# Fewer turns ahead of the grams, and layer 1 of the first half ahead of the last chunk

## The diff under test

Turns 5 and 6 leave the early steps: turn 5 stands behind the first unit of chunk 4, turn 6 behind the first unit of chunk 5. The last early step is now the last pick. Layer 1 of samples 0 to 127 moves from behind chunk 7 to behind chunk 6, on TensorE, ScalarE and VectorE, and turns 7 and 8 with their copies stand behind it, ahead of chunk 7. The nine pieces of weights, which waited for gathers 14, 16, ... 30, wait for gathers 12, 13, ... 20.

```diff
+LAYERS_BEHIND = 6
-TURNS_AFTER = (0, 2, 1, 2, 1, 1)
+TURNS_AFTER = (0, 2, 1, 1, 1, 0)
-PIECE_GATHERS = 2
+FIRST_PIECE_GATHER = 12
 # SyncE
             for i, (to, of, loaded) in enumerate(pieces):
-                sp.wait_ge(gathered[len(plan) - PIECE_GATHERS * (len(pieces) - i)], 16)
+                sp.wait_ge(gathered[FIRST_PIECE_GATHER + i], 16)
                 sp.dma_start(to, of).then_inc(loaded, 16)
 # TensorE, grams(c)
-                    if u == c * chunk_units:
+                    if u == c * chunk_units and c != LAYERS_BEHIND:
                         for step in steps_before(c + 1):
                             fill(step)
 # TensorE, the order of the whole
             for c in range(chunks):
                 grams(c)
-            first_half_layer1()
+                if c == LAYERS_BEHIND:
+                    first_half_layer1()
+                    for step in steps_before(c + 1):
+                        fill(step)
             second_half_dense(2)
             second_half_dense(3)
             first_half_layer2()
 # ScalarE (VectorE likewise, with m = 1, 3 and no copies of turns)
                     copy_gram(act, nc.scalar.copy, u, (0, 1)).then_inc(gram_act, 1)
-                    if u == c * chunk_units:
+                    if u == c * chunk_units and c != LAYERS_BEHIND:
                         for step in steps_before(c + 1):
                             empty(act, nc.scalar.copy, step).then_inc(emptied_act, 1)
-            act.wait_ge(weights_loaded, weight_loads * 16)
-            for m in range(0, m1, 2):
-                relu1(0, m)
+                if c == LAYERS_BEHIND:
+                    act.wait_ge(weights_loaded, weight_loads * 16)
+                    for m in range(0, m1, 2):
+                        relu1(0, m)
+                    for step in steps_before(c + 1):
+                        empty(act, nc.scalar.copy, step).then_inc(emptied_act, 1)
```

More of the change, by code:

```diff
@@ L745, in _ @@
                     copy_gram(dve, nc.vector.tensor_copy, u, (2, 3)).then_inc(gram_dve, 1)
-            dve.wait_ge(weights_loaded, weight_loads * 16)
-            for m in range(1, m1, 2):
-                relu1(0, m)
+                if c == LAYERS_BEHIND:
+                    dve.wait_ge(weights_loaded, weight_loads * 16)
+                    for m in range(1, m1, 2):
+                        relu1(0, m)
             relu2(0)
```

## The program it belongs to

```python
e = jnp.stack([tbl_0[ids[:, 0]], ..., tbl_25[ids[:, 25]]], axis=1)   # 2048 x 26 x 128
sd = jnp.einsum('bfd,bd->bf', e, dense)
ss = jnp.einsum('bfd,bgd->bfg', e, e)
pairs = ss[:, iu, ju]                                                  # i < j
h = jnp.concatenate([dense, sd, pairs, dense], axis=1)                 # 2048 x 607
h = jnp.maximum(h @ W_top1 + b_top1, 0.0)                              # 512
h = jnp.maximum(h @ W_top2 + b_top2, 0.0)                              # 256
y = h @ W_top3
```

## Where the time went without the edit

| what | value |
|---|---|
| time, median of 3 runs | 86.34 us (85.23 to 86.53) |
| profiled execution, its own time | 86.08 us |
| its span, core 0 (slowest) | 84.3 us, granted TensorE clock 0.980 |
| fastest core, core 4 | 80.0 us, clock 1.000 |
| TensorE matmuls, core 0 | busy 77.0 us, 91% of the span |
| ScalarE / VectorE, core 0 | 30.1 us (36%) / 34.8 us (41%) |
| TensorE's wait for a gather at L457, core 0 | 2.6 us, once |
| same wait, core 1 and core 3 | 1.3 us, once each |
| last pick of 20 matmuls, core 0 and core 4 | 6.13 us and 4.32 us |
| ScalarE copies of turn banks (L622), core 0 | 7, mean 938 ns |

### Profiler output for the unedited kernel

The page is one execution under the profiler, slowest core; times in us unless marked ns, Lnnn a source line. Parts: engine busy times, 40 slices in busy tenths (PEclk is TensorE's granted clock), DMA queues, the critical chain, the costliest instruction groups (busy, mean ns, idle before and its releaser), DMA issues.

```text
span 84.3 us, 1276 instructions; the slowest of 8 cores (80.0 to 84.3 us)
## 1 busy us (share of the span) xinstructions
PE 77.0 (91%) x454; PEld 68.5 (81%) x454; DVE 34.8 (41%) x92; ACT 30.1 (36%) x61; POOL 38.0 (45%) x73
## 2 busy tenths in 40 slices
PE   1989999999999999999993399999999979999981
PEld 1867788888888888888882387899999969998960
DVE  1689996495297000000001100238878735212131
ACT  4590000500291053002932220177878867111110
POOL 4588888878767847777044275850000000000000
PEclk9999999999999999999999965999999999999999
DMA  0999317476685786668498332432213116520000
GB/s 20 195 301 257 119 31 266 86 263 134 222 191 211 221 180 193 196 136 293 116 272 216 120 99 64 93 93 93 60 43 101 57 34 153 105 40 0 0 0 0
DMA packets 9044, 11.11 MB, mean 132 GB/s; under 512 B 5636, under 2 KB 6639, under 8 KB 9038
## 3 DMA queue, kind: packets, MB, share of 16 engines
q1 hardware_dynamic: 7870, 8.91, 34.8%
q0 software_dynamic: 1024, 2.10, 13.6%
q10 hardware_dynamic: 144, 0.03, 0.2%
HBM read 10.17 MB, written 0.87 MB: 131 GB/s over the span
## 4 chain that ended last, share of the span: by engine, by line
PE 39%; DMA 28%; POOL 22%; issue 7%; ACT 2%; DVE 0%
DMA rows<-gather_table,idx 25%; POOL rows L406 17%; PE gram_ps L481 16%; PE gram_ps L446 7%; POOL made L403 5%; PE layer_ps L497 5%; PE gram_ps L506 4%; DMA ids_in<-gather_ids 2%; PE layer_ps L491 2%; PE turn_ps L497 2%; PE gram_ps L515 1%; ACT turned L622 1%; ACT gram L603 1%; PE turn_ps L491 1%; PE turn_ps L457 1%
## 5 line engine op out<-in xcount | busy, mean ns | idle before, releaser
L406 POOL DMA_INDIRECT rows<-gather_table,idx x32 | 31.1, 972 | 8.7 <-POOL made L403 8.7
L446 PE MATMUL turn_ps<-one_hot,staged 128*128 128x256 f32 x104 | 25.7, 413 | 0.3 <-DMA staged<-tbl 0.3
L446 PEld LDWEIGHTS turn_ps<-one_hot,staged 128*128 128x128 f32 x104 | 21.6, 210 | 4.0 <-DMA staged<-tbl 0.6
L706 DVE TENSOR_SCALAR one_hot<-id_rows,row_of 128x512 f32<-128x512 f32 x44 | 17.8, 484 | 5.1 <-PE turn_ps L446 4.5
L446 PE MATMUL gram_ps<-one_hot,staged 128*128 128x256 f32 x72 | 17.8, 408 | 0.0
L446 PEld LDWEIGHTS gram_ps<-one_hot,staged 128*128 128x128 f32 x72 | 14.6, 206 | 2.3
L622 ACT COPY turned<-turn_ps 128x512 f32<-128x512 f32 (+2 forms) x7 | 6.2, 938 | 28.0 <-PE turn_ps L446 22.4
L481 PE MATMUL gram_ps<-turned 128*123 128x108 f32 x128 | 14.4, 272 | 0.6 <-ACT turned L622 0.6
L481 PEld LDWEIGHTS gram_ps<-turned 128*123 128x123 f32 x128 | 14.0, 188 | 0.9 <-ACT turned L622 0.7
L603 DVE COPY gram<-gram_ps 27x108 f32<-27x108 f32 x32 | 11.2, 349 | 5.0 <-PE gram_ps L481 3.4
L603 ACT COPY gram<-gram_ps 27x108 f32<-27x108 f32 x32 | 11.0, 344 | 3.4 <-PE gram_ps L481 3.0
(11 more groups left out here) (40 smaller groups left out, 31.9 us busy)
## 6 DMA issues: line engine op xcount, KB each, us to landing
staged<-tbl SPq DMA_DIRECT2D x6, 512.0 KB, 4.2
staged<-tbl SPq DMA_DIRECT2D x4, 640.0 KB, 4.4
wp<-w_pairs SPq DMA_DIRECT2D x3, 234.0 KB
rows<-gather_table,idx POOLq DMA_INDIRECT x32, 4.1
wd<-w_dense SPq DMA_DIRECT2D x2, 256.0 KB, 6.6
w2s<-w SPq DMA_DIRECT2D x4, 128.0 KB
gram_scratch<-gram SPq DMA_DIRECT2D x2, 169.0 KB
gram_scratch<-gram SPq DMA_DIRECT2D x1, 253.5 KB
```

What stands on the lines that cost most here:

```text
L406: nc.gpsimd.indirect_dma_start(rows[:, g, :], None, gather_table, bass.IndirectOffsetOnAxis(idx[:, g:g + 1], 0),).then_inc(gathered[g], 16)
L446: last = nc.tensor.matmul(ps[:, at * samples:(at + 1) * samples], staged[j % STAGES][0:pick_rows[j], t, :], one_hot(k)[0:pick_rows[j], t, ...
L706: last = nc.vector.tensor_scalar(one_hot(k)[0:tall, t], id_rows[0:tall, j0:j0 + count, :], row_of[tiles][0:tall, t:t + 1], None, ALU.is_equal)
```

## Forecast, written ahead of the run

TensorE was taken to bound the kernel, so only its idle time counted: 80.0 us plus 3.5 us of new idle gives 83.5, the slowest core 84.4, with 1.8 from span to time 86.2 us; 8 times in 10 between 84.7 and 88.4.

## Measured

Slower: a run takes 5.4% more time than it did.

The changed kernel takes 90.7 us (median; 90.24 to 91.17) against 86.4 us: 1.054 times the time of before, 95% interval 1.038 to 1.070. Where one die is over 1% longer than the other at a lower clock, an execution is left out of the intervals, and a variant with fewer than two others has its time without one.

What follows compares the result with a forecast made beforehand.

Steps and rivals of the forecast that it cites:

- a price for this: Tail of the kernel: idle time of 0.45 us at turns 7 and 8, 0.3 us ahead of layer 2, 1.3 us for pairs.
- The 2.6 us wait for a gather and the slow table pick behind it: Ahead of and in the last table pick on the slow cores: wait and slow stretch, 4.4 us together, should go.
- the 80.0 us that the sum started from: Core 4's span, without the gather wait; all cores were to stand near it, the worst about 1 us above.
- the copy of the last pick: Ahead of the grams: the last pick must be copied out first, 0.25 us of added idle time.
- the copies of turns 5 and 6: In the grams: 0.88 us of grams covers each turn, its copy needs about 1.1 us; 0.6 us idle each.
- of turns 7 and 8: Behind these turns: nothing covers their two copies, so 1.0 us stands open where 0.56 us was.
- the last gram copies ahead of layer 2: Layer 2 of the first half now waits for the last gram copies, about 0.3 us.
- the last pairs: Behind the last gram: store and reload take 4.8 us, TensorE has 3.5 us of work, so it idles 1.3 us.
- the slowest to 84.4: Slowest core's span after the change: 84.4 us, about its 84.3 us of before, with an undisturbed core at 83.5 us.
- from span to time: From the slowest core's span to the kernel's time: 1.8 us added, giving 86.2 us.
- the weights: Earlier loads of weights: they only compete with gathers that now have 10 us of slack; no cost in the sum.
- The rival with the clock: In the tail: new idle stretches bring the 0.5 clock, 2.2 us more, 88.4 us; slower by over 2% had 0.23.

## Review

### Why the prediction was wrong

The forecast was 86.2 us, no change; measured were 90.7 us, 5.4% slower.

**The main cause** that a run separates is that layer 1 of the first 128 samples, with turns 7 and 8 (the last transposes of gathered rows) behind it, was moved ahead of the last chunk. With these put back and all else as changed, the kernel takes 87.9 us, 1.021 times before (interval to 1.034) where the whole change is 1.054 times (from 1.038): 2.8 us of the 4.3. Moved alone, in the kernel before, they make it 91.2 us against 86.7 us. The move takes 3.3 us of matmuls from behind the last grams, where they covered the last store and reload; the work is the same, and TensorE idles instead. The forecast had a price for this, 2.05 us of its 3.5, and on a core whose gram copies start on time (an undisturbed core, below) the stretch from first gram to end was 2.5 us longer with it. What it had at nothing is a second loss: on one die the copies of the grams start late, which costs those cores 2.1 to 3.6 us and eats the gain that was to pay for the rest.

**Right: the gains.** The 2.6 us wait for a gather and the slow table pick behind it were to go. They went: in the profiled execution the granted clock is 1.00 on all cores, and the first gram starts at 49.4 to 51.1 us where it was 50.7 to 55.0. In the kernel before, with the gathers issued sooner, the four cores of the undisturbed die stand at 79.7 to 80.3 us, which agrees with the 80.0 us that the sum started from. On the clock the Trainium skill, in "TensorE: Matmul & The Clock Gate" under "What's actually happening", says that activity releases the throttle and that an idle engine falls back to 1.2 GHz; the traces agree, with 0.50 of the clock behind 2.6 us of idle time before the change, and behind waits of 2.6 and 1.3 us with turns 5 and 6 put back.

**Right, each within 0.2 us on core 5: TensorE's stalls on an undisturbed core.** For the copy of the last pick, 0.25 us forecast, 0.44 measured; for the copies of turns 5 and 6, 0.6 each, 0.57 and 0.54 measured; of turns 7 and 8, 1.0 and 0.99; for the last gram copies ahead of layer 2, 0.3 and 0.38; for the last pairs, 1.3 and 1.36 (1.0 to 1.6 over the cores). Together they add 3.7 us, 3.5 forecast, and the four cores of one die ended at 83.9 to 84.7 us where 83.5 was forecast. The last wait is a store that takes 1.78 us from issue to release and a load that takes 2.10. The Trainium skill, in "DMA: Bandwidth & Descriptors" under "Anatomy of one DMA — SWDGE (gpsimd) path", has a fixed cost of about 2.0 us, most of it the receipt of the last write, for DMAs issued from GpSimd. These two are issued from SyncE, and their 1.78 and 2.10 us, data and all, are near that figure.

**Wrong: "the slowest to 84.4".** This is the step that failed. It took all cores to be alike, to within 1 us, once the gather wait was gone, and had no term for gram copies that start late. Cores 0 to 3 ended at 86.3 to 87.8 us. On one die the copies of the grams start up to 4.0 us after the matmuls that they wait for, as long as gathers are being issued, and four gram banks can't bridge that: from first gram to end these cores took 36.4 to 37.9 us, the others 34.1 to 34.5. Starting the grams up to 5 us earlier moved them into the time of the gathers; with each gather waiting for the eighth before it and not for the third, they are over before the first gram. Then the stretch was 33.8 to 34.0 us on the same cores (the kernel as a whole took 99.5 us, as these cores then lost more ahead of the grams). A sign of it stood in the trace of before: core 5 made its first gram copies 3.5 us after its grams began, where 1.1 us is usual. The prediction passed over it.

**Wrong by 1.1 us: from span to time.** The forecast added 1.8 us to the slowest span; the profiled execution had 2.4 (90.24 - 87.8), and the median lies 0.5 us above that one, mostly because the slowest core of the other three took 88.0 to 88.7 us. With the 3.4 us of the step above (87.8 against 84.4), that is the miss of 4.5 us. The kernel before had 1.8 us in most executions and up to 2.7 in some; why is not known.

**Half right: the weights.** They were said to compete only with gathers that have slack. That holds in the full change. But they do a second thing that the prediction didn't have: SyncE issues them ahead of the stores, and with the weights alone put back on their old gathers they held the first store of core 4 to 55.9 us, for which its later gram copies waited 2.8 us. That kernel takes 92.7 us, 1.074 times before; the interval overlaps that of the whole change, and the wait for the store stands on two of its eight cores only, not on the slowest.

**The rival with the clock.** The forecast's way to slower was that new idle time in the tail brings the half clock there, 2.2 us more. In the profiled execution of the changed kernel it did not come: behind waits of 1.0 to 1.6 us for the last pairs the clock stayed at 1.00. In the other three, one to five cores have a mean clock of 0.93 to 0.98 (the slowest core 0.98 in two of them), and no trace says where. With the weights alone put back it did come on the slowest core: behind a wait of 2.36 us for the last pairs the clock fell to 0.50 and twelve matmuls took 2.78 us instead of 1.58; from there to its end that core took 1.6 us more than in the changed kernel. So the mechanism is real, and it is not what the 3.4 us of the failed step are.

**Still open** is what holds the disturbed die, the one whose copies start late. It stalls more the denser the gathers are issued (up to 4 us of late copies; some 10 us of single matmuls on its worst core with eight gathers ahead), and not once they are over. It is one die at a time: cores 4 to 7 in the trace of before, and cores 0 to 3 in all the others. On the same four cores part of the records of DMA signals is missing from the trace (669 to 746 of 1,060 are there before, 704 to 778 after, 476 to 648 with eight gathers ahead), while the other die has 1,051 to 1,060. Whether the gathers' DMAs, their signals, or the recording of the trace itself is what clogs, these runs can't tell, as all of them were recorded.

### What to carry to other kernels

Independent work moved ahead of a last dependent round trip does not get cheaper, it stops covering it: before moving a block, write down what runs in parallel with it now, and compare the time from the last producer to the last consumer (here 4.8 us, from the end of the last gram to its pairs) with the work that is left in between (6.5 us, then 3.5 us). The parts of a change may only pay together: here fewer early turns, early weights and the order of the stores hang together, and with the turns or the weights put back alone the kernel measured slower still (1.079 and 1.074 against 1.054 times before, with overlapping intervals). And when the slowest core's own trouble is taken away, ask what the next slowest core on each die will do at the new timing; the slack in a buffer ring (four units, 3.5 us) is used up by whatever else the earlier start runs into.

### What the runs showed of the hardware

- The copies that wait for finished matmuls can start late on both copying engines at the same moment, 0.8 to 4.0 us on the cores of one die, while GpSimd issues gathers; on the other die, with gathers in flight as well (the last issued at 56.65 us on core 4), the copies start on time.
- Issuing gathers eight ahead instead of three ahead brought the start of the last one from 51.9 to 57.4 us down to 47.5 to 48.1 us, left one die of the kernel before at 80 us and put the other at 86.4 to 93.9 us, where the slowest core of before had 84.3. The limit of three, which looks like a cost in the waits, protects that die here.
- Behind a wait of 2.36 us TensorE's granted clock fell to 0.50, and twelve matmuls took 2.78 us instead of 1.58; behind waits of 1.0 to 1.6 us in the same place it stayed at 1.00.
